# First loads over two DMA queues, fewer zero matmuls in the head, and the last chain's steps split between VectorE and ScalarE

## The edit

Three things. Chunks 1 and 3 of x (with K's first weight), identity and V's first weight are issued on ScalarE's DMA queue, in this order; chunks 0 and 2 and all else stay on SyncE's. The zero matmuls in the head are nine (were twelve) ahead of the first chunk, none (were three) after chunk 0, three (was one) after chunk 1, none (was one) after chunk 2. In the last chain the two later norms subtract the mean in place while GpSimd makes the power, and then each of VectorE and ScalarE scales one half row; the second quantised transpose goes to two banks, and one half is copied out by each engine. The scaling of x2 for the last sum now stands behind VectorE's copy.

```diff
--- before.py
+++ after.py
@@ -198,6 +198,7 @@
         xp_bank = [bank[3], bank[4]]
         gate_t_bank, up_t_bank = [bank[1], bank[6]], [bank[2], bank[0]]
         gu_bank, dn_bank = [bank[4], bank[3]], [bank[7], bank[2]]
+        qi_bank = [bank[5], bank[1]]
         idle_bank = bank[5]
 
         landed = [sem(f"landed{i}") for i in range(RAW)]
@@ -262,6 +263,10 @@
         xp_lo = sem("xp_lo")
         xpv_mm = sem("xpv_mm")
         magic_set = sem("magic_set")
+        x2_centred = sem("x2_centred")
+        y_centred = sem("y_centred")
+        y_scaled = sem("y_scaled")
+        qi_second = sem("qi_second")
         xb_cast = sem("xb_cast")
         smooth = sem("smooth")
         ffn_scaled = sem("ffn_scaled")
@@ -343,9 +348,11 @@
         @block.sync
         def _(sp):
 
-            for c in range(DC):
+            for c in (0, 2):
                 sp.dma_start(first[:, c, :], first_in[c]).then_inc(chunk_in[c], 16)
             for n, k in enumerate(ORDER):
+                if n == 1:
+                    continue
                 if n == INDEX[("q", 2)]:
                     sp.dma_start(mask[:, :], mask_in).then_inc(mask_here, 16)
                 if n == INDEX[("o", PAIRS // 2)]:
@@ -384,7 +391,7 @@
             deviation(2)
 
             pool.wait_ge(ffn_rows_in, 16)
-            pool.wait_ge(xb_cast, 1)
+            pool.wait_ge(xb_cast, 2)
             pool.tensor_tensor(xq[:, 1, :], x_bf, inv_x[:, 1, :], ALU.mult).then_inc(smooth, 1)
             deviation(3)
 
@@ -428,7 +435,10 @@
                 nc.scalar.copy(at[:, 0, h * P:(h + 1) * P], last_pv_bank[h][:, 0:P]).then_inc(at_hi, 1)
 
 
+            for c in (1, 3):
+                act.dma_start(first[:, c, :], first_in[c]).then_inc(chunk_in[c], 16)
             act.dma_start(ident[:, :], ident_in).then_inc(ident_set, 16)
+            act.dma_start(raw_of(ORDER[1]), source(ORDER[1])).then_inc(landed[1], 16)
             act.wait_ge(warm_set, 1)
             nc.scalar.activation(warm[:, 1:2], warm[:, 0:1], ACT.Exp)
             for c in (0, 2):
@@ -527,6 +537,9 @@
             act.wait_ge(magic_set, 1)
             nc.scalar.activation(warm[:, 1:2], warm[:, 0:1], ACT.Silu)
 
+            act.wait_ge(x2_centred, 1)
+            act.wait_ge(rstd_done, 2)
+            nc.scalar.activation(x_bf[:, D // 2:D], x2[:, D // 2:D], ACT.Identity, scale=rstd).then_inc(xb_cast, 1)
             act.wait_ge(scale_done, 1)
             for j in range(2):
                 half = xq[:, 0, j * S:(j + 1) * S]
@@ -538,9 +551,11 @@
             act.wait_ge(gu_mm, 1)
             nc.scalar.activation(silu, gu_bank[0][:, 0:FI], ACT.Silu, scale=qsc[:, 0:1]).then_inc(silu_done, 1)
             act.wait_ge(qi_mm, 1)
-            nc.scalar.activation(qit[:, :, :].rearrange("p c t -> p (c t)"), t_bank[:, 0:2 * P], ACT.Identity,
-                                 bias=neg_magic).then_inc(qi_out, 1)
-            act.wait_ge(y_done, 2)
+            nc.scalar.activation(qit[:, 0, :], qi_bank[0][:, 0:P], ACT.Identity, bias=neg_magic).then_inc(qi_out, 1)
+            act.wait_ge(y_centred, 1)
+            act.wait_ge(rstd_done, 3)
+            nc.scalar.activation(y[:, D // 2:D], y[:, D // 2:D], ACT.Identity, scale=rstd).then_inc(y_scaled, 1)
+            act.wait_ge(y_scaled, 1)
             act.dma_start(out[:, D // 2:D], y[:, D // 2:D]).then_inc(stored, 16)
 
         @block.vector
@@ -650,20 +665,17 @@
 
             norms = [0]
 
-            def scaled(dst, src):
-
-                return nc.vector.tensor_scalar(dst, src, mv[:, 0:1], rstd, ALU.subtract, ALU.mult)
-
             def part_stats(j, src):
                 ch.settle()
                 ch.step(nc.vector.bn_stats(stats[:, 6 * j:6 * j + 6], src))
 
-            def moments(n_parts):
+            def centre(rows_):
 
                 ch.settle()
-                nc.vector.bn_aggr(mv, stats[:, 0:6 * n_parts + 3]).then_inc(var_done, 1)
+                nc.vector.bn_aggr(mv, stats[:, 0:15]).then_inc(var_done, 1)
                 norms[0] += 1
-                dve.wait_ge(rstd_done, norms[0])
+                dve.wait_ge(var_done, norms[0])
+                return nc.vector.tensor_scalar(rows_, rows_, mv[:, 0:1], None, ALU.subtract)
 
             HALF_ROW = [slice(j * D // 2, (j + 1) * D // 2) for j in range(2)]
 
@@ -777,9 +789,11 @@
                 ch.step(nc.vector.scalar_tensor_tensor(x2[:, half], late_bank[j][:, 0:D // 2], gw[:, 1:2], x2[:, half],
                                                        ALU.mult, ALU.add))
                 part_stats(j, x2[:, half])
-            moments(2)
-            scaled(x_bf, x2[:, :]).then_inc(xb_cast, 1)
-            dve.wait_ge(xb_cast, 1)
+            centre(x2[:, :]).then_inc(x2_centred, 1)
+            dve.wait_ge(x2_centred, 1)
+            dve.wait_ge(rstd_done, norms[0])
+            nc.vector.tensor_scalar(x_bf[:, 0:D // 2], x2[:, 0:D // 2], rstd, None, ALU.mult).then_inc(xb_cast, 1)
+            dve.wait_ge(xb_cast, 2)
             dve.wait_ge(ffn_rows_in, 16)
             ch.step(nc.vector.tensor_tensor(xq[:, 0, :], x_bf, inv_x[:, 0, :], ALU.mult))
 
@@ -820,7 +834,9 @@
             ch.step(scale_of(in_xs, 2))
             ch.settle()
             quantise(in_xs, 2).then_inc(qi_done, 1)
-            ch.step(scaled(x2[:, :], x2[:, :]))
+            dve.wait_ge(qi_mm, 2)
+            nc.vector.tensor_scalar(qit[:, 1, :], qi_bank[1][:, 0:P], -MAGIC, None, ALU.add).then_inc(qi_second, 1)
+            ch.step(nc.vector.tensor_scalar(x2[:, :], x2[:, :], rstd, None, ALU.mult))
             ch.settle()
 
             for j, half in enumerate(HALF_ROW):
@@ -828,9 +844,10 @@
                 ch.step(nc.vector.scalar_tensor_tensor(y[:, half], dn_bank[j][:, 0:D // 2], qsc[:, 4:5], x2[:, half],
                                                        ALU.mult, ALU.add))
                 part_stats(j, y[:, half])
-            moments(2)
-            for half in HALF_ROW:
-                scaled(y[:, half], y[:, half]).then_inc(y_done, 1)
+            centre(y[:, :]).then_inc(y_centred, 1)
+            dve.wait_ge(y_centred, 1)
+            dve.wait_ge(rstd_done, norms[0])
+            nc.vector.tensor_scalar(y[:, 0:D // 2], y[:, 0:D // 2], rstd, None, ALU.mult).then_inc(y_done, 1)
 
         @block.tensor
         def _(pe):
@@ -893,15 +910,13 @@
                     for h in range(2):
                         nc.tensor.matmul(qk_bank[h][:, P:3 * P], first_k[:, c, h * P:(h + 1) * P], x_f4[:, c, :],
                                          start=c == 0, stop=c == DC - 1)
-                    if c == 0:
-                        keep_clock(3)
                     if c == 1:
                         pe.wait_ge(ident_set, 16)
                         residual(0)
                     if c > 0:
                         residual(c)
-                    if c in (1, 2):
-                        keep_clock(1)
+                    if c == 1:
+                        keep_clock(3)
                 pe.wait_ge(*landing(("q", 0)))
                 exact(v_bank[:, 0:S], lambda c: x_f4[:, c, P:2 * P], lambda c: q_raw[:, c * S:(c + 1) * S],
                       range(DC)).then_inc(q_mm, 1)
@@ -986,7 +1001,7 @@
                 ins.then_inc(o_mm, 1)
 
             pe.wait_ge(zeros_set, 1)
-            keep_clock(12)
+            keep_clock(9)
             first_pair()
             for p in range(1, PAIRS):
                 if p > 1:
@@ -1137,12 +1152,13 @@
             pe.wait_ge(*low_count(("ffn", 2)))
             pe.wait_ge(qi_done, 1)
             for c in range(2):
-                ins = nc.tensor.transpose(t_bank[:, c * P:(c + 1) * P], in_xs[:, c * P:(c + 1) * P], ident[:, :])
-            ins.then_inc(qi_mm, 1)
+                nc.tensor.transpose(qi_bank[c][:, 0:P], in_xs[:, c * P:(c + 1) * P], ident[:, :]).then_inc(qi_mm, 1)
             keep_clock(2, gate_t_bank[1])
             pe.wait_ge(qi_out, 1)
             for j in range(2):
                 for c in range(2):
+                    if j == 0 and c == 1:
+                        pe.wait_ge(qi_second, 1)
                     for part in range(2):
                         a = 2 * PIECE + c * D + j * D // 2
                         ins = nc.tensor.matmul(dn_bank[j][:, 0:D // 2], qit[:, c, :],
```

## The program it belongs to

```python
x = layernorm(x + attn(x))          # 32 heads of 128, causal, weights wq, wk, wv, wo (fp32)
x = layernorm(x + xattn(x, ctx))    # one head over 1601 context rows
# feed-forward with quantised activations
xb = x.astype(bfloat16)
qg, sg = dynamic_quant(xb, inv_gate)        # round(xs / scale), scale = max|xs| / 127 by row
qu, su = dynamic_quant(xb, inv_up)
inter = silu(qg @ w_gate.T * sg * s_gate) * (qu @ w_up.T * su * s_up)
inter = clip(inter, -10, 10).astype(bfloat16)
qi, si = dynamic_quant(inter, inv_inter)
x = layernorm(x + qi @ w_down.T * si * s_down)
```

## Baseline

| | |
|---|---|
| median of 3 runs | 234.25 us (233.2 to 263.69) |
| the profiled execution | 233.39 us, span 231.6 us |
| spans of the 8 cores | 230.2 to 231.6 us, granted clock 0.997 to 0.999 |
| TensorE busy | 222.7 us (96%) |
| VectorE, ScalarE, GpSimd busy | 164.1, 142.1, 19.0 us |
| DMA | 46.36 MB, mean 200 GB/s |

### Profiler output for the unedited kernel

One profiled execution on the slowest core, in us unless ns is written; L12 is line 12 of the kernel. 1 busy time (PEld: TensorE's weight loads), 2 busy tenths in 40 slices (PEclk: granted clock), 3 DMA queues, 4 the chain that ended last, 5 costly groups with the idle time before them and its releaser, 6 DMA issues.

```text
span 231.6 us, 4305 instructions; the slowest of 8 cores (230.2 to 231.6 us)
## 1 busy us (share of the span) xinstructions
PE 222.7 (96%) x1662; PEld 204.9 (88%) x1662; DVE 164.1 (71%) x344; ACT 142.1 (61%) x265; POOL 19.0 (8%) x16
## 2 busy tenths in 40 slices
PE   7999899999999999999999999999999999999980
PEld 3899799999999999999999999999998699988550
DVE  1269795958768595959586675949496587778744
ACT  3188795866767675858576667758585703563310
POOL 0000000041221404040100000000000100000300
PEclk9999999999999999999999999999999999999998
DMA  6999999769687969998787858586846252000001
GB/s 149 287 325 322 338 328 333 183 226 245 209 267 213 304 186 298 281 341 243 275 216 257 204 219 209 180 243 158 233 136 184 91 181 93 1 3 1 0 0 45
DMA packets 13700, 46.36 MB, mean 200 GB/s; under 512 B 1776, under 2 KB 2416, under 8 KB 13552
## 3 DMA queue, kind: packets, MB, share of 16 engines
q1 hardware_dynamic: 13392, 45.89, 65.2%
q10 hardware_dynamic: 288, 0.20, 0.3%
HBM read 45.82 MB, written 0.26 MB: 199 GB/s over the span
## 4 chain that ended last, share of the span: by engine, by line
PE 85%; DMA 5%; issue 5%; DVE 1%; POOL 1%; ACT 1%; POOLq 0%; DVEq 0%
PE bank L842 64%; PE bank L850 7%; DMA raw<-w_stream 5%; PE bank L856 3%; PE bank L1041 3%; PE bank L946 3%; PE bank L894 1%; PE bank L881 1%; PE bank L1071 1%; PE bank L983 1%; POOL raw L388 1%; ACT w_hi L397 0%; DVE raw L655 0%; PE bank L888 0%; POOLq L110 0%
## 5 line engine op out<-in xcount | busy, mean ns | idle before, releaser
L563 DVE TENSOR_TENSOR w_lo<-raw,w_hi 128x1024 fp32r<-128x1024 f32 (+1 forms) x69 | 82.4, 1213 | 6.2 <-ACT w_hi L397 4.7
L842 PE MATMUL bank<-w_hi,xt 128*128 128x256 f32 (+1 forms) x408 | 80.3, 287 | 1.0 <-ACT v L416 1.0
L397 ACT CAST w_hi<-raw 128x1024 fp32r<-128x1024 f32 (+1 forms) x69 | 70.6, 1050 | 4.6 <-DMA raw<-w_stream 4.5
L842 PEld LDWEIGHTS bank<-w_hi,xt 128*128 128x128 f32 x408 | 65.1, 189 | 1.6 <-issue 1.1
L842 PE MATMUL bank<-w_lo,xt 128*128 128x256 f32 (+1 forms) x204 | 57.7, 283 | 0.0
L842 PE MATMUL bank<-xt,w_hi 128*128 128x256 f32 x240 | 44.7, 284 | 0.0
L842 PEld LDWEIGHTS bank<-xt,w_hi 128*128 128x128 f32 x240 | 37.5, 188 | 1.3
L842 PEld LDWEIGHTS bank<-w_lo,xt 128*128 128x128 f32 x204 | 38.5, 189 | 0.2
L842 PE MATMUL bank<-xt,w_lo 128*128 128x256 f32 x120 | 33.6, 280 | 0.0
L592 DVE TENSOR_TENSOR at<-bank,at 128x256 fp32r<-128x256 f32 x15 | 6.4, 424 | 35.5 <-ACT at L424 35.5
L403 ACT ACTIVATE prob<-bank,small 128x256 f32<-128x256 f32 x32 | 14.9, 472 | 13.0 <-DVE small L573 13.0
(11 more groups left out here) (134 smaller groups left out, 274.7 us busy)
## 6 DMA issues: line engine op xcount, KB each, us to landing
raw<-w_stream SPq DMA_DIRECT2D x70, 512.0 KB, 7.0
raw<-ctx_cols SPq DMA_DIRECT2D x6, 512.0 KB, 7.6
raw<-ctx_rows SPq DMA_DIRECT2D x6, 512.0 KB, 5.7
rows<-ffn_rows SPq DMA_DIRECT2D x1, 1152.0 KB, 10.8
first<-first_in SPq DMA_DIRECT2D x4, 256.0 KB, 4.6
raw<-ctx_rows SPq DMA_DIRECT2D x1, 256.0 KB, 3.4
raw<-ctx_cols SPq DMA_DIRECT2D x1, 132.0 KB, 8.7
mask<-mask_in SPq DMA_DIRECT2D x1, 128.0 KB, 11.6
```

Of the source, the lines that this page charges most:

```text
L397: nc.scalar.copy(parts(k)[0], raw_of(k)).then_inc(hi_done["act"], 1)
L563: nc.vector.tensor_tensor(lo, raw_of(k), hi.bitcast(F32), ALU.subtract).then_inc(lo_done["dve"], 1)
L842: ins = nc.tensor.matmul(out_, lhs(a, st), rhs(b, st), start=start and k == 0, stop=stop and k == n - 1)
```

## Timing with the edit

The kernel now needs 1.2% more time.

| | before | after |
|---|---|---|
| median | 233.72 us (4 runs, 233.04 to 263.69) | 236.50 us (4 runs, 236.2 to 236.61) |
| ratio | 1 | 1.0124 (95% interval 1.0093 to 1.0155) |
| profiled execution | 233.39 us, span 231.6 us | 236.56 us, span 234.7 us |
| spans of the 8 cores | 230.2 to 231.6 us | 232.0 to 234.7 us |

The change made the kernel 1.2% slower, about 2.8 us, where 0.4 us less was forecast. In one run of before (263.69 us) the cores of one die ran at a low clock; runs like it, and those over 1.5% above the fastest of their kernel, are left out of every ratio and interval here. The slices of the page after, slowest core, stand first: TensorE is busy 6 tenths and 5 tenths in the first two slices (7 and 9 before), and the granted clock drops in the third, which no slice of before shows so early.

The account below looks back on a forecast made before the run. The fourteen middle turns, bound by TensorE's own matmuls, were to stay as they are; head 0 and tail minus 0.4 us took 233.7 us to 233.3 us, range 232.3 to 234.7.

Parts of the forecast that it names:

- Identity near 8.8 us: Head: identity, behind two 256 KB chunks on ACT's queue, lands near 8.8 us where TensorE wants it at 7.2.
- A TensorE 1 us late is just what the idle time absorbs: Head: a 1 us delay of TensorE vanishes in its 0.96 us of idle time before the matmul at 27.40.
- the head's term: Start of the program: the changed loads and fewer zero matmuls together give 0, give or take 0.5 us.
- the sum: Whole program: 233.7 us, with head 0 and tail minus 0.4 us, gives 233.3 us.
- the rival: Head: late identity and Q weight hold TensorE back 2 us or more, past the idle time; program takes 235.0 us.
- Five zero matmuls fewer win nothing: Head: dropping five zero matmuls, about 1 us, only lengthens TensorE's idle time before 27 us.
- Q's first weight may come about 1 us late: Head: the first Q weight, sharing the DMA engines with V's, may come about 1 us later.
- minus 0.4 us: Tail, all serial: 0.2 us from the halved copy plus 0.2 us at the last norm.
- The split copy: Tail: transposed pair copied in halves, 0.47 us on ACT becomes about 0.25 on each of two engines; 0.2 us saved.
- the last norm: Tail: subtraction hides behind GpSimd's 0.55 us power, half-row steps (0.73 us) run side by side; 0.2 us saved.
- the norm before: Tail, norm before the last: 0.55 us becomes about 0.5 plus a hand-over; nothing saved.

## Review

### Why the prediction was wrong

**The main cause.** The kernel got slower because the change puts chunks 1 and 3, identity and V's weight one behind the other on ScalarE's DMA queue, and TensorE wants the first three almost at once. Identity, which had been alone there, was issued at 1.65 us behind 512 KB and landed at 9.4 to 10.7 us; TensorE stood still for 2.0 to 2.6 us (on the seven cores whose records show the wait; before, none waited for it), and on three of eight cores its clock then fell. Moving identity alone to the front of that queue took the ratio to the kernel before from 1.0124 (1.0093 to 1.0155) to 1.0057 (1.0019 to 1.0094). Taking the two chunks off that queue as well, with V's weight still on it, took it to 1.0019 (0.999 to 1.0048). The intervals of the first and the last kernel are apart; those of neighbouring steps overlap, the first two barely. Identity held back alone in the kernel before, issued at 4.1 to 5.3 us instead of 0.75, cost 2.8% by itself. So the loss is the order and the sharing of the first loads; how what identity leaves divides between the chunks and V's weight stays open. The other parts of the change are cleared: with the zero matmuls put back the ratio stayed at 1.0111, and the last chain's part alone gave 0.9989 (0.9964 to 1.0014).

**"Identity near 8.8 us": mis-sized.** The forecast saw that identity would stand behind two chunks and took its landing from that of the last chunk before. The chunks did land in time (ScalarE's cast of the last two starts at 6.6 to 8.6 us after, 8.1 to 9.5 before), but identity came 2.8 us behind them on core 7. It is 128 rows of 512 bytes, and while it was read the other queue already streamed its 512 KB pieces. The DMA view of core 7, 6 to 8 us, counts the packets, megabytes and busy share of SyncE's queue (q1) and ScalarE's (q10):

```profile
q1 hardware_dynamic: 143, 0.49, 79.6%
q10 hardware_dynamic: 137, 0.15, 27.0%
```

The two queues move nearly as many packets each, and the small ones get 0.15 MB across while the large ones get 0.49. The Trainium skill, in "DMA: Bandwidth & Descriptors", section "Queues, rings and completion order", says that each DMA engine goes round between the queue rows it has work for and drains a whole packet of one before it turns to the next; counts as even as these agree with it, if what the profile counts as a packet is what the page calls one, which no run here shows. Beside a stream of long rows a queue of short rows so got a small share of the bytes, and the small load was not a quick one.

**"A TensorE 1 us late is just what the idle time absorbs": the step that failed.** Identity was put about 1 us past its use in the kernel before, and that delay was to vanish in the idle time ahead of the matmul at 27.40 us; the head's term was 0, give or take 0.5 us. The wait was foreseen, its size was not. The first Q matmul came 4.50 us later on core 7 (11.29 to 15.79): 2.49 for identity, 1.68 for the clock, 0.33 for the rest, above all a third zero matmul behind identity where there had been two. On core 5, whose clock held, it came 3.00 later (11.04 to 14.04). The idle time further down took up 1.1 us on core 7 (by the second pair's matmuls with V, at 36.65 us before and 40.01 after, the delay is 3.36) and 1.4 on core 5 (3.00 down to 1.56). So the idle time of about 1 us was read well; what fell on it was three to four and a half times as large. The head so cost core 7, the slowest, 3.36 us and not 0.

**The clock was left out.** Neither the sum nor the rival had it. Core 7 had a granted clock of 0.67 between 10 and 15 us, that is part of the time at the lower of its two levels, 1.2 GHz instead of 2.4, behind a wait of 2.56 us, while in the profile before the clock in the windows of the head was 1.00. Against core 5, which had the same wait and kept its clock, it cost 1.68 us, and as the time is that of the slowest core, one such core in eight is enough. The Trainium skill, in "TensorE: Matmul & The Clock Gate", section "What's actually happening", says that the lower clock is the default and activity lifts it. The trace agrees as far as only cores that had waited fell to it; that it is the default no run here shows, for the granted clock was 1.00 in the first 5 us. Why cores 0, 4, 5 and 6 kept their clock through waits of 2.5 to 2.6 us while core 1 lost it after 2.0 was not settled.

**Five zero matmuls fewer win nothing: as forecast, though not run alone.** Their place was filled by waiting: the nine ahead of the first chunk end at 5.1 us on core 7, and chunk 0's first matmul starts at 6.19. With all of them put back the ratio stayed at 1.0111.

**"Q's first weight may come about 1 us late": not what counted.** With the whole change no trace shows TensorE waiting for it, as TensorE was later still. V's weight did come late: its cast started at 12.9 to 14.1 us, 11.5 to 13.5 before. Behind identity's delay that was hidden; with identity moved to the front of its queue and nothing else changed, it showed as waits of 0.3 to 1.5 us on six cores.

**The last chain, "minus 0.4 us": its parts as forecast, the sum too large.** The split copy gave 0.22 us on core 7 (0.98 to 0.76 from transpose to matmul), the last norm 0.16 (1.65 to 1.49), the norm before nothing, as forecast; yet from the 22 zero matmuls ahead of the chain to the end the gain is 0.25 us (18.78 to 18.53). With the last chain changed alone the whole program took 0.2 us less, inside the noise.

**The rival**, a late identity and Q weight that hold TensorE up by 2 us or more, named the right way out for identity, but priced it at 235.0 us where 236.5 was measured: it had the wait and not the clock.

### What to carry to other kernels

Before a load is moved to another queue, list for each load when its first reader wants it, and keep what is wanted first at the front of its queue, small loads above all: 64 KB in rows of 512 bytes issued ahead of the stream landed in 2.8 to 3.9 us, and issued behind two chunks or into the stream in 7.7 to 9.5 us. What a second queue changed most here is who is served first: in the first 10 us the cores moved 199 to 229 GB/s with it and 190 to 202 before, so a little more came in, and the load that TensorE wanted came later. When a change can make TensorE wait a few microseconds, price the wait and then the stretch behind it at the lower clock, on the unluckiest core.

### What the runs showed of the hardware that was not expected

- In the kernel before with identity's load held back until chunk 1 had landed, it was alone on ScalarE's queue, issued between 4.1 and 5.3 us into a busy SyncE stream, and was waited for until 12.1 to 13.9 us. On core 0 it was issued at 5.11 us, and no packet of its queue is in the records before 9.5 us; then its 128 rows took some 3 us more. From 10 to 11 us the two queues moved 86 and 71 packets. Why the first packet came over 4 us after the issue was not tried.

```profile
q1 hardware_dynamic: 86, 0.31, 80.6%
q10 hardware_dynamic: 71, 0.04, 22.8%
```

- The same load order does not give the same landing on every core: with the whole change the first chunk landed 3.1 us after issue on four cores and 5.0 to 5.9 us after on the other four.
- The fall of the clock differs by core and execution: in the four timed executions of the change the core that was slowest always had a mean clock of 0.981 to 0.990, but that was core 7 twice, core 0 once, and cores 3 and 5 together once. The kernel before has such cores too, but seldom: in 4 of 19 executions one core took 234.0 to 235.4 us, at a clock of 0.988 to 0.998.
